# Expert rows of a fused image-text block: 62 gathers for an image instead of 63, and 128 row fetches by SyncE

**Profiler page.** One profiled execution on the slowest core, in us unless ns is written; L12 is line 12 of the kernel. 1 busy time (PEld: TensorE's weight loads), 2 busy tenths in 40 slices (PEclk: granted clock), 3 DMA queues, 4 the chain that ended last, 5 costly groups with the idle time before them and its releaser, 6 DMA issues.

```text
span 2722.6 us, 44908 instructions
## 1 busy us (share of the span) xinstructions
PE 1711.6 (63%) x10784; PEld 1431.5 (53%) x10784; DVE 1844.4 (68%) x10627; ACT 1120.8 (41%) x3507; POOL 1918.2 (70%) x2020
## 2 busy tenths in 40 slices
PE   6948485665748667584866658586665758664312
PEld 4737464554636556473665547465554646553202
DVE  2567785758778675877867587786758777674621
ACT  1305344352534535253443525344353534444213
POOL 0037777777777777777777777777777777777775
PEclk8859696887978787687868867696887869687655
DMA  3013333333333333333333333333333333333332
GB/s 125 1 53 107 109 112 107 114 106 113 108 112 109 107 113 106 114 108 112 107 107 113 107 113 107 113 107 108 113 106 113 107 108 108 108 107 107 109 108 83
DMA packets 115296, 285.67 MB, mean 105 GB/s; under 512 B 37264, under 2 KB 47792, under 8 KB 114864
## 3 DMA queue, kind: packets, MB, share of 16 engines
q0 software_dynamic: 96768, 264.37, 33.5%
q1 hardware_dynamic: 18208, 19.29, 2.3%
q10 hardware_dynamic: 144, 0.39, 0.0%
HBM read 277.72 MB, written 2.06 MB: 103 GB/s over the span
## 4 chain that ended last, share of the span: by engine, by line
POOL 53%; issue 22%; DVE 14%; PE 8%; ACT 1%; DMA 1%; DVEq 0%; POOLq 0%; SPq 0%; ACTq 0%
POOL s_ring L408 53%; PE ps L491 6%; DVE s_ring L1298 2%; DVE s_h L1141 2%; DVE s_i L1182 2%; DVE s_s L1171 1%; PE ps L775 1%; DVE s_bpos L1201 1%; DMA s_ring<-rows,s_idx 1%; DVE s_stats L999 1%; ACT s_prob L865 0%; DVE s_best L1196 0%; DVE s_rs L1016 0%; DVE s_rs L1014 0%; DVE s_rs L1012 0%
## 5 line engine op out<-in xcount | busy, mean ns | idle before, releaser
L408 POOL DMA_INDIRECT s_ring<-rows,s_idx x2016 | 1918.0, 951 | 785.9 <-issue 783.5
L1298 DVE CUSTOM_DVE_ANT_0 s_ring<-s_ring,ps 126x128 f32<-126x128 f32 x2016 | 435.1, 282 | 381.1 <-DMA s_ring<-rows,s_idx 352.7
L946 ACT ACTIVATE s_ring<-s_ring,s_val 126x128 f32<-126x128 f32 x2016 | 610.1, 398 | 190.2 <-DVE s_val L1321 190.1
L775 PE MATMUL ps<-s_w_tok,s_ring 126*128 126x126 f32 x2016 | 344.9, 332 | 366.7 <-ACT s_ring L946 349.8
L775 PEld LDWEIGHTS ps<-s_w_tok,s_ring 126*128 126x128 f32 x2016 | 295.1, 176 | 395.4 <-ACT s_ring L946 358.7
L491 PE MATMUL ps<-s_w_moe,s_hidT 128*126 128x128 f32 x2048 | 294.0, 291 | 66.9 <-DVEq L1147 46.2
L1141 DVE SCALAR_TENSOR_TENSOR s_h<-ps,s_wmoe,s_h 126x128 f32<-126x128 f32 x1024 | 287.7, 343 | 64.6 <-PE ps L491 37.7
L491 PEld LDWEIGHTS ps<-s_w_moe,s_hidT 128*126 128x126 f32 x2048 | 275.7, 202 | 105.0 <-ACT s_hidT L900 58.9
L491 PE MATMUL ps<-s_hnTB,s_w_moe 128*128 128x252 f32 x1024 | 293.6, 413 | 0.0
L900 ACT ACTIVATE s_hidT<-ps 128x504 f32<-128x504 f32 x256 | 148.1, 584 | 266.5 <-PE ps L491 266.5
L491 PEld LDWEIGHTS ps<-s_hnTB,s_w_moe 128*128 128x128 f32 x1024 | 190.9, 207 | 25.7 <-issue 10.2
(11 more groups left out here) (147 smaller groups left out, 2454.8 us busy)
## 6 DMA issues: line engine op xcount, KB each, us to landing
s_ring<-rows,s_idx POOLq DMA_INDIRECT x2016
s_patches<-patches SPq DMA_DIRECT2D x16, 294.0 KB, 3.1
s_w_moe<-pack_moe SPq DMA_DIRECT2D x1, 4128.0 KB, 15.7
s_moved_rows<-s_ring SPq DMA_DIRECT2D x192, 16.0 KB
out<-s_y SPq DMA_DIRECT2D x32, 63.0 KB
s_h<-txt SPq DMA_DIRECT2D x16, 77.0 KB
s_w_pk<-pack_pk SPq DMA_DIRECT2D x1, 1127.5 KB, 18.4
s_moved_rows<-s_ring SPq DMA_DIRECT2D x64, 15.0 KB
```

The costliest lines, as they stand in the source:

```text
L408: pool.indirect_dma_start(ring[:, k % SLOTS, r, :], None, rows, bass.IndirectOffsetOnAxis(ap=idx[:, k // HQ, col:col + 1], axis=0),).then_ ...
L775: last = pe.matmul(ps[0:D, 7, j * S:(j + 1) * S], row_of(k, r)[:, D:2 * D], ident[0:S, 0:S], start=k % HQ == 0 and r == 0, stop=k % HQ == ...
L946: last = act.activation(row, row, ACT.Copy, scale=val[:, k % 2, r:r + 1])
L1298: dve.tensor_tensor_reduce(out=row, in0=row, in1=qcur[:, k // HQ, :], scale=1.0, scalar=0.0, op0=ALU.mult, op1=ALU.add, accum_out=xd[:, b, ...
```

**Old kernel.**

| what | value |
|---|---|
| time before, median of 3 runs | 2718.5 us (2718.36 to 2723.09) |
| profiled execution, its own time | 2724.48 us |
| span of its profile | 2722.6 us |
| GpSimd (POOL) busy | 1918.2 us (70%), 2016 gathers |
| VectorE (DVE) busy | 1844.4 us (68%) |
| TensorE (PE) busy | 1711.6 us (63%) |
| ScalarE (ACT) busy | 1120.8 us (41%) |
| granted TensorE clock, mean | 0.758 |
| mean busy share of the DMA engines, slices 4 to 39 | 0.3 |
| chain that ended last | POOL 53%, issue 22%, DVE 14%, PE 8% |

**Task.**

```python
indices = jnp.take_along_axis(all_idx, best_pos, axis=-1)   # (tokens, 8 heads, 8)
w_down = w_down_embed[indices]                               # 16384 rows of 128
w_up = w_up_embed[indices]
x = jnp.einsum('nd,nhkd->nhk', q_tok, w_down)
x = jax.nn.gelu(x)
vals = x * jax.nn.softmax(best_s, axis=-1)
out = jnp.einsum('nhk,nhkd->nd', vals, w_up)
```

**Change tried.** Of the 64 rows of each token, 62 are now gathered. The spare lanes carry 2 x 62 of the last rows. 128 rows are left for each image: the 63rd of all 126 tokens and the last of two tokens. VectorE copies their numbers to a small tile, SyncE writes them with two DMAs into a list in one partition (enlist), loads the list into registers, eight numbers at a time, and issues one DMA of 1 KB for each row (fetch). The fetches stand in SyncE's queue between its moves, in parts of 16 rows. The product of the last quarter's second half waits for both halves of the fetches too.

```diff
-LANES, HALFTOK = 128, S // 2
-GCOLS = KPT - 1
+LANES = 128
+GC = (62, 62)
+GCOLS = max(GC)
+SINGLES = 128
+BATCH = 8
...
+            def enlist(pair, j):
+
+                sp.wait_ge(singles_sb[j].sem, singles_sb[j].at(pair, 1))
+                sp.sem_inc(passed_sp, 1)
+                with nc.allow_non_contiguous_dma(reason="one index of a token to one place of the list"):
+                    sp.dma_start(singles[0:1, j, 0:S], singles_idx[:, j, 0:1]).then_inc(listed[j].sem, 16)
+                    sp.dma_start(singles[0:1, j, S:SINGLES], singles_idx[2 * GC[j]:S, j, 1:2]
+                                 ).then_inc(listed[j].sem, 16)
+
+            def fetch(pair, j, part, parts):
+
+                if part == 0:
+                    sp.wait_ge(listed[j].sem, listed[j].at(pair, 32))
+                    sp.sem_inc(passed_sp, 1)
+                    sp.wait_ge(up_mm.sem, up_mm.at(pair - 1, (j + 1) * HQ))
+                    sp.sem_inc(passed_sp, 1)
+                n = SINGLES // parts
+                for at in range(part * n, (part + 1) * n, BATCH):
+                    _, rows_of = nc.values_load_multi_w_load_instructions(
+                        singles[0:1, j, at:at + BATCH], [mybir.EngineType.SP], min_val=0, max_val=NE * NE - 1,
...
+                    for i, row in enumerate(rows_of):
+                        to = (single_rows[at + i:at + i + 1, j, :] if at + i < S
+                              else moved_rows[2 * GC[j] + at + i - S:2 * GC[j] + at + i - S + 1, j, :])
+                        sp.dma_start(to, rows[bass.ds(row, 1), :]).then_inc(fetched[j][(at + i) % 2].sem, 16)
...
             def serve(pair, ahead=None, first=False):

+                enlist(pair, 0)
+                fetches(pair, 0, (0, 1))
+                if not first:
+                    move(pair - 1, NQ - 1)
                 if ahead is not None:
                     load_patches(ahead)
-                move(pair, 0)
+                fetches(pair, 0, (2, 3))
                 if not first:
                     store(pair - 1, 1)
-                for k in range(1, HQ + 1):
-                    move(pair, k)
+                move(pair, 0)
+                fetches(pair, 0, (4, 5))
+                enlist(pair, 1)
+                move(pair, 1)
+                fetches(pair, 0, (6, 7))
+                fetches(pair, 1, (0,))
+                move(pair, 2)
+                fetches(pair, 1, (1, 2, 3))
+                move(pair, 3)
+                fetches(pair, 1, (4, 5))
+                move(pair, HQ)
                 store(pair, 0)
+                fetches(pair, 1, (6, 7))
                 move(pair, HQ + 1)
                 if ahead is not None:
                     load_txt(ahead)
                 move(pair, HQ + 2)
-                move(pair, HQ + 3)
...
+                        for h in range(2 if gathers_of(k) < QK - 1 else 0):
+                            dve.sem_inc(passed_dve, 1)
+                            dve.wait_ge(fetched[k // HQ][h].sem, fetched[k // HQ][h].at(pair, 16 * SINGLES // 2))
```

More of the change, by code:

```diff
@@ L53, with gathered_by @@
 HK = QK // 2
-LANES, HALFTOK = 128, S // 2
-GCOLS = KPT - 1
+LANES = 128
[3 more added lines that the diff above has]
+BATCH = 8
 def gathers_of(k):
-    return QK - 1 if k % (QUARTERS // 2) == QUARTERS // 2 - 1 else QK
+    j, q = divmod(k, QUARTERS // 2)
+    return min(QK, GC[j] - q * QK)
+def gathered_by(k):
+    return sum(gathers_of(i) for i in range(k % SLOTS, k + 1, SLOTS))
 A_STEPS, B_STEPS, E_STEPS = 45, 202, 158
@@ L133 @@
     "pk": {"w_q": (128, PH * 128), "b_q": (128, PH), "keys": (128, PH * NE), "iota": (S, TOPK),
-           "lane": (S, LANES), "nth": (S, GCOLS)},
+           **{f"lane{c}": (S, LANES) for c in sorted(set(GC))}, **{f"nth{c}": (S, c) for c in sorted(set(GC))}},
 }
@@ L270, in fusion_program @@
         moved_rows = sb("moved_rows", [S, 2, 2 * D])
+        single_rows = sb("single_rows", [S, 2, 2 * D])
+        singles_idx = sb("singles_idx", [S, 2, 2], U32)
+        singles = sb("singles", [1, 2, SINGLES], U32)
         wcur = sb("wcur", [S, 2, KPT])
@@ L285, in row_of @@
         def row_of(k, r):
+            j = k // (QUARTERS // 2)
             if r < gathers_of(k):
                 return ring[0:S, k % SLOTS, r, :]
-            return moved_rows[:, k // (QUARTERS // 2), :]
+            return moved_rows[:, j, :] if r == QK - 1 else single_rows[:, j, :]
         HID_BANKS, QH_BANKS = (2, 5), (5, 2, 3, 5)
@@ L358, in fusion_program @@
         idx_mm = signal("idx_mm", 2)
-        gathered = [signal(f"gathered{n}", 2 * 16 * gathers_of(n)) for n in range(SLOTS)]
+        gathered = [signal(f"gathered{n}", 16 * gathered_by(n + SLOTS)) for n in range(SLOTS)]
+        singles_sb = [signal(f"singles_sb{j}", 1) for j in range(2)]
+        listed = [signal(f"listed{j}", 32) for j in range(2)]
+        fetched = [[signal(f"fetched{j}{h}", 16 * SINGLES // 2) for h in range(2)] for j in range(2)]
         moved = [signal(f"moved{n}", 2 * 2 * 16, credit=2 * 2 * 16) for n in range(SLOTS)]
@@ L432, in move @@
                 j, n, at = k // HQ, gathers_of(k), (k % HQ) * QK
+                per = GC[j]
                 if k % HQ == 0:
@@ L436, in move @@
                     sp.sem_inc(passed_sp, 1)
-                sp.wait_ge(gathered[k % SLOTS].sem, gathered[k % SLOTS].at(pair, 16 * n * (k // SLOTS + 1)))
+                sp.wait_ge(gathered[k % SLOTS].sem, gathered[k % SLOTS].at(pair, 16 * gathered_by(k)))
                 for half in range(2):
-                    sp.dma_start(moved_rows[half * HALFTOK + at:half * HALFTOK + at + n, j, :],
+                    sp.dma_start(moved_rows[half * per + at:half * per + at + n, j, :],
                                  ring[S + half:S + half + 1, k % SLOTS, 0:n, :]
                                  ).then_inc(moved[k % SLOTS].sem, 16)
+            def enlist(pair, j):
[15 more added lines that the diff above has]
+                        singles[0:1, j, at:at + BATCH], [mybir.EngineType.SP], min_val=0, max_val=NE * NE - 1,
+                        skip_runtime_bounds_check_because="the list holds row numbers made of two places below 128")
+                    for i, row in enumerate(rows_of):
+                        to = (single_rows[at + i:at + i + 1, j, :] if at + i < S
+                              else moved_rows[2 * GC[j] + at + i - S:2 * GC[j] + at + i - S + 1, j, :])
+                        sp.dma_start(to, rows[bass.ds(row, 1), :]).then_inc(fetched[j][(at + i) % 2].sem, 16)
             def store(pair, j):
@@ L446, in store, with fetches @@
                              y[:, j, :]).then_inc(stored[j].sem, 16)
+            def fetches(pair, j, parts):
+                for part in parts:
+                    fetch(pair, j, part, 8)
             def serve(pair, ahead=None, first=False):
+                enlist(pair, 0)
+                fetches(pair, 0, (0, 1))
+                if not first:
+                    move(pair - 1, NQ - 1)
                 if ahead is not None:
                     load_patches(ahead)
-                move(pair, 0)
+                fetches(pair, 0, (2, 3))
                 if not first:
                     store(pair - 1, 1)
-                for k in range(1, HQ + 1):
-                    move(pair, k)
+                move(pair, 0)
[9 more added lines that the diff above has]
+                move(pair, HQ)
                 store(pair, 0)
+                fetches(pair, 1, (6, 7))
                 move(pair, HQ + 1)
@@ L482, in _ @@
                 serve(pair)
+            move(PAIRS - 1, NQ - 1)
             store(PAIRS - 1, 1)
@@ L762, in lanes @@
                     pe.wait_ge(idxf_sb.sem, idxf_sb.at(pair, j + 1))
-                    mm(idx_ps[:, j, :], ident[0:S, :], idxf[:, j, 0:GCOLS], True, False)
-                    mm(idx_ps[:, j, :], W("pk", "lane"), tail[:, j, :], False, True).then_inc(idx_mm.sem, 1)
+                    n = GC[j]
+                    mm(idx_ps[:, j, 0:n], ident[0:S, :], idxf[:, j, 0:n], True, False)
+                    mm(idx_ps[:, j, 0:n], W("pk", f"lane{n}"), tail[:, j, 0:n], False, True).then_inc(idx_mm.sem, 1)
                 return lanes
@@ L1234, in best_rows @@
                         dve.sem_inc(rows_sb.sem, 1)
-                    dve.tensor_scalar(tail[:, j, :], W("pk", "nth"), idxf[:, j, GCOLS:KPT], None, ALU.mult
+                    n = GC[j]
+                    dve.tensor_scalar(tail[:, j, 0:n], W("pk", f"nth{n}"), idxf[:, j, KPT - 1:KPT], None, ALU.mult
                                       ).then_inc(idxf_sb.sem, 1)
+                    if n < KPT - 1:
+                        dve.tensor_copy(singles_idx[:, j, :], idxf[:, j, KPT - 2:KPT]).then_inc(singles_sb[j].sem, 1)
                 return best_rows
@@ L1261, in indices @@
                 if not isinstance(pair, int) or pair > 0:
-                    dve.wait_ge(gathered[SLOTS - 1].sem, gathered[SLOTS - 1].at(pair - 1, (j + 1) * 16 * (QK - 1)))
```

(15 more changed lines are left out.)

**Predicted.** The prediction took SyncE to replace GpSimd as the pace: 2718.5 us less 40 us of dropped gathers is 2678.5, plus 288 us (18 us a pair, 16 times) gives 2966 us, with a range of 2670 to 3300 us.

**After the run.** The kernel now needs 13.6% more time.

The changed kernel takes 3090.5 us (median of 4 runs, 3082.9 to 3092.0), against 2718.4 us before: 1.136 times as long, 95% interval 1.134 to 1.139. That is 372 us more, although GpSimd makes 32 gathers less.

The account below looks back on a forecast made before the run.

Parts of the forecast that it names:

- The saving: On GpSimd, 32 gathers fewer at 1.25 us each: 40 us, all on the path, giving 2678.5 us if nothing else binds.
- The cost of a fetch: On SyncE, 0.43 us to issue plus an estimated 0.2 us for register and address: about 0.63 us, 161 us for 256.
- SyncE's other work: SyncE's 16 moves, two stores, two loads and four list DMAs in each pair: 12 us.
- The step that failed: SyncE needs 173 us a pair against GpSimd's 155 and sets the pace: 18 us a pair, 288 us in all.
- The path: SyncE sets the pace through moves that free ring slots and fetched rows each image's last quarter waits for: 288 us.
- The way to the other side: On SyncE, a fetch fits into 0.56 us, so SyncE stays hidden and the kernel takes 2680 us; faster had chance 0.42.

**Why the direction was right and the reason was not.**

The main cause of the loss is the place of one entry in SyncE's queue. The gathers go in quarters, 0 to 7 for a pair of images, and a move is SyncE's copy of a quarter's spare lanes out of the ring. The rows of quarter 3, the last of the pair's first image, were ready, but their move stood behind 64 row fetches of the pair's second image, which nobody needed yet. VectorE could not finish the first image without it and waited 35 us. TensorE therefore freed the ring slot late. GpSimd, which had set the pace, waited for slots 414 us over the kernel, against 2 us before, and most of that was for this one: 364 us were left when the other late move, that of quarter 7, was brought forward alone. With those 64 fetches put behind the moves of quarters 2 and 3, and nothing else touched, the time fell from 3090.5 to 2731.2 us. With the move of quarter 7 also put ahead of the next pair's list and fetches it fell to 2680.8 us, 40 us under the kernel before.

- The saving was forecast as 32 gathers x 1.25 us = 40 us. That held: with the single fetches replaced by a few block loads of fixed rows the kernel took 2680.0 us, against 2720.6 us for the kernel before as it ran beside it: 40.6 us less.
- The cost of a fetch was forecast as 0.63 us: 0.43 us for the issue, from the mean of larger DMAs, and 0.2 us for the register and the address. It measured 0.51 us. The issue of one row took 0.22 us, half of what was taken; the load and the address with their gaps took the other 0.29 us, more than was taken.
- SyncE's other work was forecast as 12 us of a pair. It measured about 24 us (154.7 us of work less 130 us of fetches), twice as much; the two DMAs of a list alone took 0.87 and 0.66 us where 0.36 us each were taken.
- The step that failed is the next one: SyncE was forecast to need 173 us for a pair and so to become the pace. In the pair read its work measured 154.7 us (184.8 us for the pair, less 30.1 us of waits), no more than the 155 us of 124 gathers. With the same 256 fetches, and only the moves of quarters 2, 3 and 7 put ahead of those that held them up, SyncE worked 154.4 us of a pair of 155.8 us, and the kernel was faster than before. The amount fitted, if only just; the order did not.
- The path was named rightly in part: "through the moves that free ring slots and the fetched rows that the last quarter of each image waits for". Of these two it was the moves. But it was taken as the way in which a full SyncE would be felt, while SyncE had 30 us of waits in the pair read.
- The way to the other side (SyncE stays hidden) was put as a fetch that fits into 0.56 us, with 2680 us. The fetch did fit, at 0.51 us, and the kernel still took 3090 us. The prediction weighed only amounts: it read the new queue order in the diff and did not ask what stands ahead of each move.
- The forecast of 2966 us was 248 us above before, and 372 us were measured. That the forecast pointed to the slower side is luck: a sum too large (173 us a pair instead of 155) stood in for a loop that it did not see. With the measured sizes the same reasoning gives about 2680 us.

The loop explains why 32 us of misplaced fetches cost some 30 us in a pair. In the changed kernel the store of the second image's output waits for VectorE; after it SyncE needs 76.6 us, in which it waits for nothing and issues 128 fetches, until the move of quarter 3 has landed; from there it takes VectorE and TensorE 108.2 us until the next such output is summed and stored (104 us where the move of quarter 7 is early). Each stretch begins where the other ends, so their sum, 184.8 us, is the length of a pair by the way they are cut; what makes it a loop is the two waits, VectorE's for the move and SyncE's for the output. Neither engine is busy all the time: VectorE works 115 of 185 us. Taking 64 fetches out of the first stretch shortens it by 32.5 us, to a loop of 152 us, less than GpSimd's 155 us. What is left of the loss is 3 us a pair on the mean of 16: with the move of quarter 7 early as well, the time fell from 2731.2 to 2680.8 us.

**What to carry to other kernels.**

When work is added to a queue that is served in order, a sum of durations against the period is only half of the test. For each entry that was there before, ask what now stands ahead of it, when its data were ready, and who waits for it; and look for a wait in the same queue for the engine that it keeps waiting, for then the two run in turn instead of side by side. Background work goes behind the entries that release others, even where the queue as a whole has time.

**What the runs showed of the hardware.**

- The issue of a DMA on SyncE depended on its shape more than I had thought: 218 ns for one row of 1 KB from the table to one partition, 582 ns at the median for a move of one partition's rows to 14 or 16 partitions, 0.36 us for a store of 126 rows, and 868 ns for a list of 126 single numbers. Bytes do not order them: the move carries 16 KB, the cheaper store 63 KB.
- Loading eight numbers from one partition of SBUF, where the kernel's tiles lie, into registers took 784 ns at the median, 98 ns a number. The Trainium skill, Runtime: NRT & Kernel Launch, section "Instruction fetch mechanics", gives about 200 ns for a register even in bulk, where the page speaks of loads from HBM, where the tables lie. The loads here came from SBUF and cost about half of that; for a list like this kernel's the 98 ns decide.
- The gathers themselves were not slowed by the 256 small fetches of a pair: GpSimd was busy 951 ns with one in the mean before and 952 ns after.
